# Another order of TensorE's attention step, a later split on Pool, and statistics in pieces

### What is the reference?

```python
x = x + tanh(g_xattn[0]) * cross_attention(layernorm(x), ctx, ctx, ...)
x = x + tanh(g_ffn[0]) * quantised_ffn(layernorm(x), w_gate, w_up, w_down)
x = x + tanh(g_xattn[1]) * masked_cross_attention(ctx, layernorm(x), mask, ...)
x = x + tanh(g_ffn[1]) * last(layernorm(x), ...)

def last(x, ...):
    x = conv1d(x, conv_w) + conv_b                    # 3 taps over the tokens
    q, k, v = split(x @ wqkv.T + bqkv)                # 16 heads of 8
    attn = softmax(q @ k.T / sqrt(8))                 # 512 x 512 per head and batch
    x = layernorm(x + (attn @ v) @ wo.T + bo)
    probs = softmax(x @ gate_w + gate_b)
    h = relu(x @ w1[e] + b1[e])                       # 8 experts, 512 wide
    return layernorm(x + sum(probs[e] * (h @ w2[e] + b2[e])))
```

### What was edited?

It has five parts. On TensorE a step's second scores come right behind its first, the turn of the output comes behind the product instead of ahead of the third scores, and the fourth scores come ahead of the second pair for the maxima. Pool waits for the first quad's cut of the maxima (`a_cut`) before it splits batch 1's q and k. Nine 128x128 products whose result nobody reads stand ahead of the feed-forward part's turns. VectorE takes batch 0's statistics in two halves and spreads them over steps 21 and 22, with the root behind them, half a step later. ScalarE's part of that norm comes between the second and third exponentials of step 22 instead of ahead of the first.

```diff
@@ Pool @@
             pool.wait_ge(pool_out, 16 * 4)
+            pool.wait_ge(a_cut, 2)
             for n in range(3):
                 src = qkr if n else qkf
                 pool.tensor_copy(parts[:, n], src).then_inc(qk_cut, 1)
@@ ScalarE @@
-            SIDE = {22: "norm", 27: "logits", 29: "probs"}
+            SIDE = {27: "logits", 29: "probs"}
...
                     if step == 19:
                         gate(0, "turn")
+                    elif step == 22:
+                        gate(0, "norm")
@@ TensorE @@
+            idle_products(9, bank=2)
             for b in range(B):
                 pe.wait_ge(f_qx, b + 1)
                 tr(1, b, xn)
...
                 if 0 <= step < GROUPS:
                     shifted_scores(step, 0)
+                    shifted_scores(step, 1)
                 if step + LEAD < GROUPS:
                     max_scores(step + LEAD, 0)
...
-                if 0 <= step < GROUPS:
-                    shifted_scores(step, 1)
                 if step in (19, 25):
                     gate(0, {19: "turn", 25: "x1"}[step])
                 elif step == 20:
                     gate(0, "wo")
-                elif 6 <= step <= 22 and step % 4 == 2 or step in (27, 30, 34):
-                    pv_turn(step // 4 - 1)
                 if step in AHEAD:
                     hidden(AHEAD[step][0])
                 if 0 <= step < GROUPS:
                     shifted_scores(step, 2)
                 if 1 <= step <= GROUPS:
                     pv(step - 1)
+                if 6 <= step <= 22 and step % 4 == 2 or step in (27, 30, 34):
+                    pv_turn(step // 4 - 1)
+                if 0 <= step < GROUPS:
+                    shifted_scores(step, 3)
                 if step + LEAD < GROUPS:
                     max_scores(step + LEAD, 1)
...
-                if 0 <= step < GROUPS:
-                    shifted_scores(step, 3)
@@ VectorE @@
+            def ln_rows(src, first, tiles):
+                for t in tiles:
+                    dve.bn_stats(st[:, t, :], src[:, first + t, :]).then_inc(ln_st, 1)
+
             def ln_stats(n, b, src, first):
+                ln_rows(src, first, range(TB))
+                ln_spread(n, b)
+
+            def ln_spread(n, b):
                 k = ln_i(n, b)
-                for t in range(TB):
-                    dve.bn_stats(st[:, t, :], src[:, first + t, :]).then_inc(ln_st, 1)
                 dve.wait_ge(ln_st, TB * (k + 1))
...
+                elif stage in ("stats0", "stats1"):
+                    dve.wait_ge(a_max, m_i("wo", 0) + 1)
+                    ln_rows(xa, 0, range(0, 2) if stage == "stats0" else range(2, TB))
+                elif stage == "spread":
+                    ln_spread(4, 0)
...
-            SIDE = {(20, 1): "wo", (21, 0): "stats", (22, 0): "root", (26, 0): "logits", (27, 0): "probs"}
+            SIDE = {(20, 1): "wo", (21, 0): "stats0", (21, 1): "stats1", (22, 0): "spread", (22, 1): "root", (26, 0): "logits", (27, 0): "probs"}
```

More of the change, by code:

```diff
@@ L1718, in gate @@
                                       bc[:, 1:2, :].to_broadcast([P, TB, D]), ALU.add).then_inc((a_max, w_add)[b], 1)
+                elif stage in ("stats0", "stats1"):
[3 more added lines that the diff above has]
+                    ln_spread(4, 0)
                 elif stage == "stats":
[L1720 to L1723, removed]
+                    dve.wait_ge(w_add, 1)
                     ln_stats(4, b, xa, b * TB)
```

### What did one profiled run look like?

One profiled execution on the slowest core, in us unless ns is written; L12 is line 12 of the kernel. 1 busy time (PEld: TensorE's weight loads), 2 busy tenths in 40 slices (PEclk: granted clock), 3 DMA queues, 4 the chain that ended last, 5 costly groups with the idle time before them and its releaser, 6 DMA issues.

```text
span 457.4 us, 5698 instructions
## 1 busy us (share of the span) xinstructions
PE 402.2 (88%) x2004; PEld 219.6 (48%) x2004; DVE 303.3 (66%) x557; ACT 233.5 (51%) x464; POOL 91.8 (20%) x65
## 2 busy tenths in 40 slices
PE   8999997947886886889899998799999999999994
PEld 8686896426754575683212222223234444343441
DVE  3788876599889889357888888771124643564344
ACT  3855455686344666421077777657824443424330
POOL 5028740000026776123600000040000000000000
PEclk9999999875999999999679999979989999999999
DMA  7945000000002300064423000000101111110200
GB/s 237 233 114 185 2 0 1 0 0 2 0 1 88 96 1 1 1 175 102 118 74 88 2 1 2 2 2 1 49 23 47 35 35 43 28 41 29 69 0 23
DMA packets 24449, 22.32 MB, mean 49 GB/s; under 512 B 9519, under 2 KB 18869, under 8 KB 24421
## 3 DMA queue, kind: packets, MB, share of 16 engines
q1 hardware_dynamic: 23592, 21.34, 16.9%
q0 software_dynamic: 160, 0.39, 0.3%
q10 hardware_dynamic: 669, 0.23, 0.2%
HBM read 18.12 MB, written 3.70 MB: 48 GB/s over the span
## 4 chain that ended last, share of the span: by engine, by line
PE 63%; DVE 18%; POOL 7%; ACT 5%; issue 3%; DMA 2%; SPq 0%; DVEq 0%; ACTq 0%; POOLq 0%
PE ps L1233 13%; PE ps L1244 12%; PE ps L1137 7%; PE ps L1125 5%; PE ps L1040 4%; POOL reg L513 3%; PE ps L993 3%; PE ps L1114 3%; POOL reg L484 2%; ACT reg L775 2%; DVE nm L1672 2%; PE ps L1027 2%; DVE reg L1425 2%; PE ps L921 2%; PE ps L1074 1%
## 5 line engine op out<-in xcount | busy, mean ns | idle before, releaser
L1672 DVE TENSOR_REDUCE nm<-ps 128x2 f32<-128x1024 f32 x64 | 75.9, 1219 | 17.5 <-PE ps L1114 17.0
L775 ACT ACTIVATE reg<-ps 128x512 f32<-128x512 f32 x128 | 69.1, 600 | 34.4 <-PE ps L1125 34.4
L1755 DVE TENSOR_TENSOR reg<-reg,ffnT 128x512 f32<-128x512 f32 x64 | 42.8, 690 | 49.7 <-ACT reg L819 35.5
L819 ACT ACTIVATE reg<-ps,cols 128x512 f32<-128x512 f32 x64 | 43.6, 687 | 60.9 <-PE ps L1233 60.9
L1233 PE MATMUL ps<-xT,wreg 128*128 128x512 f32 x128 | 61.7, 608 | 0.0
L1244 PE MATMUL ps<-reg,wreg 128*128 128x512 f32 x128 | 59.5, 608 | 0.0
L1125 PE MATMUL ps<-prep,Kst 50*128 50x512 bf16 x128 | 40.9, 410 | 3.8 <-ACT reg L775 3.8
L484 POOL TENSOR_TENSOR reg<-reg,sr 128x1232 f32<-128x1232 f32 x16 | 35.9, 2249 | 22.4 <-DVE sr L1436 13.6
L1244 PEld LDWEIGHTS ps<-reg,wreg 128*128 128x128 f32 x128 | 24.3, 194 | 29.8 <-issue 28.3
L1040 PE MATMUL ps<-vreg,reg 128*128 128x128 f32 x320 | 38.3, 275 | 0.0
L1040 PEld LDWEIGHTS ps<-vreg,reg 128*128 128x128 f32 x320 | 37.0, 192 | 0.7 <-issue 0.7
(11 more groups left out here) (204 smaller groups left out, 577.0 us busy)
## 6 DMA issues: line engine op xcount, KB each, us to landing
ffnT<-probs_d SPq DMA_DIRECT2D x16, 256.0 KB, 3.1
wreg<-in_L_ffn_w SPq DMA_DIRECT2D x1, 2048.0 KB, 10.5
qk_stacks<-reg SPq DMA_DIRECT2D x8, 192.0 KB, 2.9
prep<-qk_stacks SPq DMA_DIRECT2D x6, 192.0 KB, 3.7
Kst<-qk_stacks SPq DMA_DIRECT2D x6, 192.0 KB, 4.7
wreg<-in_L_xattn_w_q SPq DMA_DIRECT2D x2, 512.0 KB, 6.6
wreg<-in_L_xattn_w_k SPq DMA_DIRECT2D x2, 512.0 KB, 7.9
wreg<-in_L_xattn_w_v SPq DMA_DIRECT2D x2, 512.0 KB, 8.0
```

The source lines that it names most:

```text
L775: act.activation(Eb[:, n % NE, :], ps[:, e_bank("scores", n), :], ACT.Exp, scale=SH ** -0.5)\
L819: act.activation(hT[:, y % 2, c, :], ps[:, 2 + n % 2, :], ACT.Relu, bias=cols[:, y % E * EC + c:y % E * EC + c + 1]).then_inc(m_relu, 1)
L1672: dve.tensor_reduce(nm[:, it % 2, 2 * p:2 * p + 2, t], ps[:, bank:bank + 2, :], AX.X, ALU.max, negate=True).then_inc(a_max, 1)
L1755: dve.tensor_tensor(hT[:, y % 2, c, :], hT[:, y % 2, c, :], pbc[:, y % PB], ALU.mult).then_inc(m_scaled, 1)
```

### What were the times without the change?

| | before |
|---|---|
| time, median of 3 (lowest to highest) | 457.96 us (457.01 to 462.29) |
| the profiled execution: its time, its span | 459.18 us, 457.4 us |
| TensorE busy | 402.2 us, 88% |
| VectorE busy | 303.3 us, 66% |
| ScalarE busy | 233.5 us, 51% |
| Pool busy | 91.8 us, 20% |
| row maxima on VectorE (L1672) | 64 of 1219 ns |
| exponentials on ScalarE (L775) | 128 of 600 ns |
| chain that ended last | TensorE 63%, VectorE 18%, Pool 7%, ScalarE 5% |

### Faster or slower?

Faster: a run takes 1.6% less time than it did.

The kernel after took 449.46 us, median of 4 runs (449.01 to 449.84); the kernel before took 457.49 us in the runs beside it (4 runs, 452.70 to 462.29). The ratio is 0.984, with a 95% interval of 0.9804 to 0.9876, so the kernel is 1.6% faster. Medians are of all runs, while ratios and intervals leave out slow runs, those more than 1.5% above the fastest of their kernel, and so the two need not agree. The profiled execution took 449.48 us, with a span of 447.7 us. TensorE is busy for 396.6 us (402.2 before), VectorE 301.8 (303.3), ScalarE 233.7 (233.5), Pool 91.7 (91.8).

The account below looks back on a forecast made before the run. The prediction took a step-to-step loop as the attention bound, with VectorE the limit after the change. Order 4.4, Pool's later start 3.4 and idle products 1.5 summed to 9.3 us, giving 448.5 us, range 443.5 to 454.5.

Parts of the forecast that it names:

- The loop from step to step: Attention loop: fourth scores to fourth scores takes 2.59 us; removing the 0.23 us pair helps cut a quad from 11.7 to 10.9.
- the turn's wait: Attention loop, once a quad: the output's turn waits for VectorE, stretching its step to 3.66 us; behind the product that wait is over.
- The late cast: Attention stage's start: VectorE cast took 2.13 us beside a Pool subtraction; Pool beginning later gives 1.9 us, 1.5 more if clock holds.
- The idle products: Before the feed-forward part's first products: nine products fill a 2.16 us gap, avoiding 0.57 clock from 80 to 84 us: 1.5 us.
- the half clock from 299 to 305 us: Middle of the attention loop: TensorE's slow stretch may stay or move, counted as 0.
- The route to slower: Attention loop: waits for VectorE's reductions bring half clock mid-loop, giving back 8 us; with a cast collision near 458 us; slower by over 2%: 0.04.
- The statistics in pieces: VectorE in the attention loop: splitting the statistics lets the reductions through; no gain of its own in the sum.

### Why the time fell to 449.5 us, and what the prediction had right and wrong

**The main cause** is TensorE's order of an attention step: the second scores right behind the first, the fourth ahead of the second pair for the maxima, and the turn of the output behind the product with the values. About as much again goes with fewer stretches at half clock. In the kernel before a quad of four steps took 11.70 us. It took 10.55 us in the two kernels with the new order, the whole change and the order alone, and 11.70 in the three others measured with all of the old order: the change without the order, Pool's wait alone, the idle products alone. What that is worth shows best between the whole change and the change without the order, whose traces have half clock in the same four places up to 444 us (from 96 us on, near 137 and 185, and from 230): their spans are 447.7 and 451.6 us, so the order gives 3.9 of the 9.7 us between the profiled kernels before and after, 3.43 of them in three quads, from product 4 to product 16 (the products with the values, counted from 0). The other 5.8 us lie between the kernel before (457.4 us) and the change without the order: 2.02 from the first reduction of the maxima to product 4, 2.99 from product 16 to 31 and 1.66 behind that, less 0.87 ahead of the first reduction. There the two differ in the late cast on VectorE, which is part of the 2.02, and above all in half clock: by the windows of the profile it held for some 44 of the first 444 us of the kernel before, and for some 27 of the other two. The profiled kernel before is an ordinary one, as its mean clock, 0.950, is also the median of 32 further runs.

With the order alone the kernel took 450.2 us against 458.7, and with the whole change 449.5 against 457.5. At like mean clocks of TensorE the order alone is worth some 5 to 8 us (spans of 446.3 us at a clock of 0.963 against 451.3 at 0.961), and the whole change no more (447.6 and 448.0 at 0.963). The two shortest spans of the order alone, 446.3 and 446.4 us, are shorter than all four of the whole change (447.2 to 448.0). So at like clock no run shows a gain from the other parts beside the order. What they go with is the clock itself: all eight runs that have them together, with and without the order, had mean clocks of 0.961 to 0.973, and of 32 runs of the kernel before only two reached 0.961.

**The loop from step to step, and the turn's wait: right in kind, undersized per quad.** The prediction said that a step was set by the loop from the fourth scores over their exponential, the third scores, the product and the second pair for the maxima. Taking the pair out of the loop should save 0.23 us a step. With only that done (and the second scores behind the first) the plain step went from 2.59 to 2.38 us. With only the turn moved, its step went from 3.66 to 2.74 us and the next one from 2.59 to 3.18. The prediction put a quad at 10.9 us, a little above the 10.7 counted for VectorE's work; it is 10.55. That count took each reduction at 1.22 us; in a row they come closer, three in 3.48 us and five in 5.97. VectorE is near full, as forecast: with the order alone it is busy for 25.2 us of 26 (23.0 before). That it alone now sets the quad was not tested: two of the four steps take 2.37 and 2.63 us, as they did with only the scores moved, where VectorE still had idle time. Between the first reduction and the last product, the whole change is 4.55 us shorter (116.74 us) than the change without the order (121.29 us), where 4.4 were forecast. The near match hides two errors: each quad saved 1.15 us instead of 0.8, but behind product 16 the order saved only 0.31 us, where five and a half quads had been counted.

**Each half needs the other.** With the scores first and the turn left ahead of the product, the turn waited for VectorE all the same and its step grew to 3.92 us; with the turn alone moved, the pair still lay in the loop. The quads were 11.31 and 11.37 us, and the kernels took 455.7 and 454.8 us against 458.1.

**The late cast: right alone, but it does not add.** The prediction gave Pool's later start 1.9 us for the cast and 1.5 for the clock behind it. With Pool's wait alone the cast took 0.18 instead of 2.13 us, the clock held until 224 us, and the second product came 3.35 us sooner after the first reduction. In the kernel before the Pool subtraction began at 217.53 us and the cast at 217.55, and they ended within 0.03 us of each other. By the Trainium skill, page "SBUF — State Buffer", section "SBUF: two separate sides", a GpSimd operation and a VectorE operation in a two-port mode share a pair of ports: the one that starts first holds it as an exclusive lock for its whole instruction, and the other waits. The 2.13 us agree with it; in which mode the cast ran no run here shows. Beside the new order little of the gain is left by the fifth product: 32.55 us from the first reduction with the whole change, 32.69 with the order alone. Two things stand against it there. The second cast now meets Pool's last addition and takes 1.41 us instead of 0.17, and the half clock, put off until 230 us, falls on the loop's first steps, which came 4.3 and 3.5 us apart. With the order alone the 7 us at half clock were over by 229 us.

**The idle products: the stretch was right, the gain did not last.** The clock was full from 80 to 84 us, where it had been 0.57, and the reduction that ends the first half of the products came 1.76 us sooner (86.43 instead of 88.19), for 1.5 forecast. That the idle products did this is likely but not shown: the three traces with them have no half clock there, but of the five without them two have none either. In the profiled execution of the whole change the gain was lost again: TensorE came back at half clock after gaps at 137 and at 185 us, and the attention stage began 1.49 us later than in the profiled kernel before. The spell at 185 us also came in three kernels that have no idle products. With the idle products alone neither spell came and the kernel took 455.1 us against 458.7. By the Trainium skill, page "TensorE: Matmul & The Clock Gate", section "What's actually happening", TensorE's clock is at half by default and activity lifts it, and one kernel can have more or fewer slow products at its start from run to run. In the middle of this kernel the traces show such a difference too: the same gap of 2.16 us at about 77 us left the clock at full in one kernel and at 0.57 in another.

**The step that failed** is the sum, 4.4 + 3.4 + 1.5 = 9.3 us, as it took independent terms, and set 0 for the half clock from 299 to 305 us and for all other spells. Alone, the order gave 8.5 us and the rest 6.3 (both against 458.7), together 8.0 (against 457.5). In the profiled pair the idle products' gain became -1.49 us by the first reduction, while the missing spells near 299 and 337 us gave about 2.4 us (55.83 us from product 16 to 31 in the kernel before, 53.46 with the idle products alone, which had no such spell) and 1.6 us. So it is partly luck that the time came within 1 us of the forecast of 448.5: a gain that was not there and two that had been set at nothing nearly cancel. A gain of over 2% had been held a little more likely (0.52) than one within 2% (0.44), and it was 1.6%. The route to slower, a tighter loop whose waits bring the half clock on in its middle, did not come: from 238 to 444 us no window of the kernel after shows it.

What stays open is which part the missing half clock is owed to. The four runs with the whole change lie within 0.8 us of each other at clocks of 0.963 to 0.967, and the change without the order had 0.961 to 0.973, but the order alone had 0.945 to 0.963, Pool's wait alone 0.949 to 0.972 and the idle products alone 0.946 to 0.961, so no single part was shown to keep the clock. The statistics in pieces, and ScalarE's part of that norm, were not run alone. From product 16 to 31 the change without the order takes 52.84 us and the idle products alone 53.46, which leaves some 0.6 us for them at most; beside the new order they show nothing, as the order alone takes 52.10 us there and the whole change 52.53.

### What carries over to other kernels?

Where no engine is full and a step has a fixed period, look for the loop that runs through several engines from one step to the next, and move out of it, by the order of an engine's queue, whatever the loop does not need. Then see which engine becomes nearly full, and move what waits for it too: here each half of the new order alone gave about a third of the whole (0.39 and 0.33 us of 1.15 a quad). Two gains that lie in the same stretch, such as a shorter wait and a clock that holds, are not to be added before each was seen beside the other. When a change has several parts, run the main one alone too: here it did as well at like clock as all five together. A kernel whose clock differs from run to run is compared by stretches at full clock, and its runs at like mean clocks.

### What did the runs show of the hardware that was not expected?

A tiny cast on VectorE (128x16) took 1.41 to 2.14 us when a Pool operation on two SBUF tensors ran beside it, and 0.17 to 0.23 us otherwise. A 128x4 multiplication on VectorE took 2.54 us (0.15 in the attention stage) while a Pool addition of 128x1232 ran (3.23 us), in the kernel before and after alike. Moving one Pool block changed which cast was hit, not whether one was.

Half clock came behind gaps of TensorE as short as 1.77 us (at 184 us in the kernel after; 2.16 us at 77 us in the kernel before), but not in every execution, and its cost is paid by what comes behind the gap: 20 products took 3.49 us instead of 2.23 at 186 us.
